# First projection placed ahead of the taps' spreading, on its own load, with z and the taps' scaling behind it

## The chip, the cores and the metric

The kernel runs on the 8 cores of one Trainium2 chip. Cores 0 to 3 work on the first image of a batch of two, cores 4 to 7 on the second; each writes a quarter of its image. The metric is the device time in microseconds of the slowest core, and of several runs the median counts. The engines are named as the profile names them: PE (TensorE, matmuls), PEld (its weight loads), DVE (VectorE), ACT (ScalarE), POOL (GpSimd) and SP (SyncE, which mostly issues DMAs). ACT issues DMAs too; those of SP travel in queue q1, those of ACT in queue q10.

## The reference, cut to what matters

Two layers follow each other, and the change lies in the start of the first. With `x` of shape (2, 96, 96, 96):

```python
def _L0_conv_ref(x, W_in, b_in, w_dw, b_dw, ...):       # called with _gn(x), added to x
    xz = jnp.einsum('bchw,ce->bhwe', x, W_in) + b_in     # 96 -> 2*192 channels
    xx, z = jnp.split(xz, 2, axis=-1)
    xc = jnp.transpose(xx, (0, 3, 1, 2))
    xc = conv_general_dilated(xc, w_dw, (1, 1), 'SAME', feature_group_count=192) + b_dw   # 3x3, per channel
    xc = silu(xc)
    ...                                                  # selective scan over 9216 positions in 4 directions
    out = yn * silu(z) @ W_out
x = x + _L0_conv_ref(_gn(x), ...)
x = x + _L1_conv_ref(_gn(x), ...)                        # a second scan layer, then a merge of four directions
```

## The kernel before

Each core holds its whole image as `xr`, 96 channels on the partitions by 9216 positions. The program has five phases between barriers of all engines: the start with the convolution (barrier 0), the scan of layer 0 (barrier 1), its normalisation and output projection (2), the scans of layer 1 (3) and the merge (4). Within a phase every engine has its own instruction list, written by hand, and semaphores connect them. Nothing is reordered by a scheduler, so an engine that waits holds back all that stands behind it in its list.

The start goes like this. SP loads the image in six pieces and then `inner`, one row of ones with a zero border (L568, the "edge", semaphore `edge_in`); it stands as channel 97 of the padded image and brings the bias in. ACT issues the loads of the constants (L892), and then the projection weights `p_wi`, 97 partitions of 192 values (L893), the taps as per-partition scalars, `taps` (L894), and the taps of the first 128 channels as one long row on one partition, `tap_row` (L895). All three of these increment the one semaphore `conv_weights_in`. DVE computes the group statistics (L1214), then normalises the upper half of the image into `p_xp` (L1239), and ACT the lower half (L913); both increment `padded_ready`.

The convolution of the 192 channels is done in two ways. PE does the first 128 channels of all image rows: `spread_taps` (L1536) copies the tap row onto 97 partitions by three matmuls against a row of ones, DVE multiplies them with `p_wi` (L1250, "the scaling of the taps"), ACT rounds the products to their high part (`taps_hi`, L971), POOL computes the low part (L770), and then the loop over 12 row groups (L1622) runs 27 matmuls for each group, for nine taps and three products of high and low parts (L1646). For each group ACT rounds the image rows (`high_rows`, L935), POOL makes their low part (L775) and ACT applies the silu (L991). DVE does the rest tap by tap: set 0 is the last 64 channels, with both image halves on 128 partitions, and set 1 is the first 128 channels of the lower image half. Its input `p_x2` comes from `project(i)` on PE (L1554): ten projections for set 0 (L1561, four matmul records each) and ten for set 1 (L1564, two records each), which use two PSUM banks in turn and which ACT copies out (`copy_projection`, L938). DVE's `add_tap` (L1255) then makes 18 instructions for set 0 and 18 for set 1 (L1260 for the first tap, L1263 for the others). Row groups 5, 7 and 10 end with `silu_part` on ACT (L930), which waits for the taps of set 0, of the lower half of set 1 and of its upper half.

The gate `z` is projected by PE in 18 chunks (`project_z`, L1545, two matmuls each, L1551 and L1552), ACT applies the silu (`silu_z`, L917), and SP stores it. Three chunks (`Z_EARLY`) come before the row groups and the others are spread over them.

PE's order in the program is spread_taps, projections 0 to 9, z chunks 0 to 2, projections 10 to 19, and then the row groups. ACT's is copies 0 to 9, silu of z chunks 0 to 2, `taps_hi`, copies 10 to 19, high_rows. A PE projection waits until the projection two before it was copied; `project_z` waits for the scaled taps (`conv_weights_ready`).

```python
            spread_taps()
            pe.wait_ge(edge_in, 16)
            pe.wait_ge(padded_ready, 2)
            for i in range(XB):
                project(i)
            for c in range(Z_EARLY):
                project_z(c)
            for i in range(XB, 2 * XB):
                project(i)
```

Of the kernel before, what the change touches and what calls it, by code (L numbers as in the profile page):

```python
# [30 lines left out]
ALU = mybir.AluOpType  # L31
# [3 lines left out]
C, H, W = 96, 96, 96  # L35
L = H * W
D = 192
# [75 lines left out]
def vmamba_then_s6(nc, x, win, wdw, wdv, v192, wxp, alog, dp, wdel, wout, w1, b1, yw, yb, wt, bm, ow, ob, const, inner,  # L113
                   pick, out):
    ctx = ExitStack()
    with ctx:
# [3 lines left out]
        def sem(name):  # L120
            return ctx.enter_context(nc.semaphore(name))
# [210 lines left out]

        conv_weights_in = sem("conv_weights_in")
# [555 lines left out]
        def _(act):  # L889
# [3 lines left out]
            act.dma_start(p_wi, win[:, 0:D]).then_inc(conv_weights_in, 16)  # L893
            act.dma_start(taps[:, :, :], wdv).then_inc(conv_weights_in, 16)  # L894
# [71 lines left out]
            for i in range(XB):  # L966
                copy_projection(i)
            for c in range(Z_EARLY):
                silu_z(c)
            act.wait_ge(conv_weights_ready, 3)  # L970
            act.copy(taps_hi, p_wa).then_inc(taps_high, 1)  # L971
            for i in range(XB, 2 * XB):
                copy_projection(i)
# [235 lines left out]
        def _(dve):  # L1209
# [36 lines left out]
            dve.wait_ge(conv_weights_in, 48)  # L1246
            for b, (first, last) in enumerate(TAP_GROUPS):
                dve.wait_ge(taps_spread, b + 1)
                spread = TAP_BANKS[b][0:C + 1, 0:(last - first) * 128].rearrange("p (t d) -> p t d", d=128)
                dve.tensor_tensor(p_wa[:, first:last, :], spread,  # L1250
                                  p_wi[:, 0:128].unsqueeze(1).broadcast_to([C + 1, last - first, 128]), ALU.mult) \
                    .then_inc(conv_weights_ready, 1)


# [11 lines left out]
            for set_ in range(2):  # L1266
                dve.wait_ge(projection_copied, XB * (set_ + 1))
                if set_ == 0:
                    for tap in range(9):
                        for half in range(2):  # L1270
                            add_tap(0, tap, half, (tap - 1) * 2 + half + 1)
                else:
                    for half in (1, 0):
                        for tap in range(9):
                            add_tap(1, tap, half, 18 + 9 * (1 - half) + tap)
# [244 lines left out]
        def _(pe):  # L1520
# [15 lines left out]
            def spread_taps():  # L1536
                pe.wait_ge(conv_weights_in, 48)
# [30 lines left out]
            spread_taps()  # L1568
            pe.wait_ge(edge_in, 16)
            pe.wait_ge(padded_ready, 2)  # L1570
            for i in range(XB):
                project(i)
            for c in range(Z_EARLY):
                project_z(c)
            for i in range(XB, 2 * XB):
                project(i)
# [405 lines left out]
```

## Time and profile before

| what | us |
|---|---|
| median of 3 runs | 2826.16 |
| fastest, slowest run | 2823.26, 2858.22 |
| the profiled execution's own time | 2847.2 |
| span of its slowest core (core 3) | 2845.4 |
| spans of all eight cores | 2802.2 to 2845.4 |

The profile is of one execution, on the core that took longest. Times in its rows are microseconds from the start of the span unless they are marked ns. A timeline row gives start, duration from the first to the last of the instructions merged in it, engine, line, operation, what is written and read, the count, and in brackets the idle time of the engine just before and what ended it. A matmul of 32-bit values leaves two records. The execution's time is 1.8 us more than the span.

### The profile page before, as it was taken

What the parts mean: (1) busy time and instruction counts of PE and PEld (TensorE: products, weight loads), DVE (VectorE), ACT (ScalarE), POOL (GpSimd) and SP (SyncE); (2) the same over time, 40 slices, a digit from 0 to 9 for tenths busy, and PEclk for the clock granted to TensorE, in tenths of its full rate; (3) what the DMA queues carried; (4) which work ended last, traced back from release to release, by engine and by line L of the source; (5) the groups of instructions that cost most, each with busy time, mean ns of one, the idle gap of its engine ahead of it and who ended that gap; (6) DMA issues with size and microseconds to landing.
All of it is one profiled execution on the core that took longest, in us unless ns stands there. A gap on an engine that the chain in (4) does not pass through costs nothing. (4 is left out here: it accounts for less than half of the span.)

```text
span 2845.4 us, 43437 instructions; the slowest of 8 cores (2802.2 to 2845.4 us)
## 1 busy us (share of the span) xinstructions
PE 2350.4 (83%) x13642; PEld 1702.7 (60%) x13642; DVE 2601.3 (91%) x2471; ACT 2341.3 (82%) x3908; POOL 2303.0 (81%) x909
## 2 busy tenths in 40 slices
PE   4988888898888888888888888887887678887599
PEld 1746666676666666666666666666665554443498
DVE  5969999999999999999999999999999977699843
ACT  3449999999999999999999999999999865477621
POOL 2349999999999999999999999999999944442310
PEclk9989999888999999999999999999999989798588
DMA  3431112111111111211112121111111259446730
GB/s 85 127 105 43 57 47 63 42 61 49 50 56 49 61 56 42 64 42 61 56 47 63 38 61 49 50 60 39 53 48 38 71 125 213 142 176 217 230 98 9
DMA packets 78970, 216.56 MB, mean 76 GB/s; under 512 B 12428, under 2 KB 17430, under 8 KB 78135
## 3 DMA queue, kind: packets, MB, share of 16 engines
q1 hardware_dynamic: 74548, 200.35, 23.3%
q0 software_dynamic: 3392, 12.98, 1.5%
q8 instruction: 112, 1.84, 0.3%
q14 instruction: 114, 0.93, 0.1%
q10 hardware_dynamic: 804, 0.46, 0.1%
HBM read 137.04 MB, written 76.71 MB: 75 GB/s over the span
## 5 line engine op out<-in xcount | busy, mean ns | idle before, releaser
L1337 DVE TENSOR_TENSOR_SCAN arena<-banks,carry,arena 128x512 f32<-128x512 f32 x1728 | 2046.8, 1263 | 18.5 <-ACT banks L1014 16.7
L804 POOL TENSOR_TENSOR arena<-arena 128x1536 f32<-128x1536 f32 x576 | 1972.5, 3482 | 0.2 <-issue 0.2
L1701 PE MATMUL banks<-cst,arena 128*128 128x128 f32 x10512 | 1361.4, 279 | 346.9 <-DVE arena L1337 171.2
L1701 PEld LDWEIGHTS banks<-cst,arena 128*128 128x128 f32 x10512 | 1179.0, 143 | 763.7 <-DVE arena L1337 575.6
L1014 ACT ACTIVATE banks<-arena,aneg 128x512 f32<-128x512 f32 x1728 | 1195.8, 692 | 106.4 <-DVE arena L1337 103.1
L1024 ACT ACTIVATE arena<-banks,cct 128x384 f32<-128x384 f32 x1152 | 651.2, 565 | 12.3 <-PE banks L1701 11.4
L1696 PE MATMUL banks<-arena,cst 128*128 128x512 f32 x612 | 319.1, 604 | 0.7 <-ACT arena L964 0.7
L783 POOL TENSOR_TENSOR arena<-arena 128x1024 f32<-128x1024 f32 x54 | 129.3, 2394 | 37.0 <-DVE arena L1299 37.0
L1434 DVE TENSOR_TENSOR_SCAN arena<-arena 128x768 f32<-128x768 f32 x66 | 118.2, 1814 | 4.7 <-DMA h_d<-arena 2.5
L1873 PE MATMUL banks<-y_hi,w 128*128 128x384 f32 x384 | 113.6, 374 | 0.0
L1617 PE MATMUL banks<-arena,wdl 97*128 97x512 f32 x216 | 112.9, 607 | 0.6 <-ACT cct L960 0.3
L1822 PE MATMUL banks<-arena,cst 128*128 128x480 f32 (+1 forms) x192 | 77.5, 566 | 40.4 <-DVE arena L1434 39.9
L824 POOL TENSOR_TENSOR arena<-arena 128x512 f32<-128x512 f32 (+1 forms) x36 | 46.0, 1299 | 75.2 <-ACT arena L1119 72.5
L1836 PE MATMUL banks<-arena 96*128 96x384 f32 x288 | 104.4, 516 | 1.8 <-DVE arena L1414 1.5
L1193 ACT CAST y_hi<-arena 128x384 fp32r<-128x384 f32 x48 | 24.6, 513 | 98.6 <-DVE arena L1490 98.1
L1263 DVE SCALAR_TENSOR_TENSOR arena<-arena,taps 128x2304 f32<-128x2304 f32 x32 | 97.2, 3074 | 0.6
L1696 PEld LDWEIGHTS banks<-arena,cst 128*128 128x128 f32 x612 | 94.0, 194 | 2.6 <-ACT arena L964 1.5
L1822 PEld LDWEIGHTS banks<-arena,cst 128*128 128x128 f32 x192 | 40.3, 275 | 78.1 <-issue 76.4
L860 POOL TENSOR_TENSOR arena<-arena 128x384 f32<-128x384 f32 x24 | 34.7, 1453 | 63.0 <-ACT arena L1141 63.0
L1490 DVE SCALAR_TENSOR_TENSOR arena<-banks,b1s,arena 128x384 f32<-128x384 f32 x48 | 29.2, 615 | 61.6 <-PE banks L1857 59.9
L1836 PEld LDWEIGHTS banks<-arena 96*128 96x128 f32 x288 | 58.0, 205 | 45.1 <-ACT arena L1141 8.2
L1155 ACT COPY arena<-arena 128x1536 f32<-128x1536 f32 x24 | 68.2, 2841 | 17.7 <-DVE arena L1434 17.7
(158 smaller groups left out, 1954.4 us busy)
## 6 DMA issues: line engine op xcount, KB each, us to landing
arena<-bc_d SPq DMA_DIRECT2D x144, 512.0 KB, 3.8
h_d<-arena SPq DMA_DIRECT2D x96, 384.0 KB, 2.4
arena<-u_d SPq DMA_DIRECT2D x36, 256.0 KB, 4.0
z_d<-arena SPq DMA_DIRECT2D x18, 256.0 KB, 2.1
u_d<-arena SPq DMA_DIRECT2D x4, 1152.0 KB, 6.0
arena<-u_d SPq DMA_DIRECT2D x36, 128.0 KB, 4.2
yf_d<-arena SPq DMA_DIRECT2D x18, 256.0 KB, 4.3
yb_d<-arena SPq DMA_DIRECT2D x18, 256.0 KB, 4.3
```

Of the source, the lines that this page charges most:

```text
L783: pool.tensor_tensor(du[:, m % 2, ks, :], dt[:, m % 2, ks, :], u_of(m, pair), ALU.mult).then_inc(du_ready, 2)
L804: pool.tensor_tensor(dbu[:, g % DBU_RING, ks, :], du[:, c % 2, ks, :], b, ALU.mult).then_inc(dBu_ready, 1)
L1014: act.activation(DA[k % 2][:, :], dt[:, c % 2, k, :], ACT.Exp, scale=aneg[:, n * KT + k:n * KT + k + 1]) \
L1024: act.activation(sc[:, use % SC_RING, :], P[b % 2][:, 0:UC], ACT.Copy, scale=cct[:, c % 3, b, n:n + 1]) \
L1337: dve.tensor_tensor_scan(h[:, g % H_RING, k, :], DA[k % 2][:, :], dbu[:, g % DBU_RING, k, :], carry[:, n, k:k + 1], ALU.mult, ALU.add).the ...
L1434: dve.tensor_tensor_scan(l_h[:, n % HRING, :], a, v, start, ALU.mult, ALU.add).then_inc(l1_scanned, 1)
L1617: pe.matmul(delta_bank(m, i)[:, :], wdl[:, i * 128:(i + 1) * 128], xd[0:97, :], start=True, stop=True) \
L1696: pe.matmul(delta_bank(m, i)[:, :], ident, part[:, i % 2, :], start=False, stop=True, skip_group_check=True) \
L1701: return pe.matmul(to, of, ident, start=first, stop=True, is_transpose=True, skip_group_check=True)
L1822: mm = pe.matmul(to[:, at:at + n_], ident, of, start=True, stop=True)
L1836: pe.matmul(bank[i % 2 * 3 + j][:, 0:R4], l_w[:, w * 128:(w + 1) * 128], xr[:, r * R4:(r + 1) * R4], start=True, stop=True).then_inc(l1_ps ...
L1873: mm = pe.matmul(bank[j][:, 0:TM], w, y, start=(n + i == 0), stop=(n == 2 * NDIR - 1 and i == 2))
```

## The change

The projection weights and the per-partition taps get semaphores of their own, so that the one that all three loads shared is left to the tap row. PE waits for the projection weights, the edge and the padded image, makes projections 0 to 9, then spreads the taps, then makes projections 10 to 19, and then z chunks 0 to 2. DVE no longer scales the taps first: it waits for the projection weights and `taps`, and scales between the first tap of set 0 and the second. ACT makes `taps_hi` behind copy 13, and the silu of the three z chunks behind copy 19.

```diff
--- before.py
+++ after.py
@@ -330,6 +330,8 @@
         z_silu = sem("z_silu")
         z_stored = [sem(f"z_stored_{q}") for q in range(2)]
 
+        projection_weights_in = sem("projection_weights_in")
+        taps_in = sem("taps_in")
         conv_weights_in = sem("conv_weights_in")
         conv_weights_ready = sem("conv_weights_ready")
         taps_spread = sem("taps_spread")
@@ -890,8 +892,8 @@
 
             for to, of in ((cst[:, :], const), (vec[:, :], v192), (wz[:, :], win[0:C, D:2 * D]), (aneg[:, :], alog)):
                 act.dma_start(to, of).then_inc(norm_weights_in, 16)
-            act.dma_start(p_wi, win[:, 0:D]).then_inc(conv_weights_in, 16)
-            act.dma_start(taps[:, :, :], wdv).then_inc(conv_weights_in, 16)
+            act.dma_start(p_wi, win[:, 0:D]).then_inc(projection_weights_in, 16)
+            act.dma_start(taps[:, :, :], wdv).then_inc(taps_in, 16)
             act.dma_start(tap_row, wdw[:, 0:128].unsqueeze(0)).then_inc(conv_weights_in, 16)
             act.wait_ge(norm_weights_in, 64)
 
@@ -965,12 +967,13 @@
 
             for i in range(XB):
                 copy_projection(i)
+            for i in range(XB, 2 * XB):
+                copy_projection(i)
+                if i == XB + 3:
+                    act.wait_ge(conv_weights_ready, 3)
+                    act.copy(taps_hi, p_wa).then_inc(taps_high, 1)
             for c in range(Z_EARLY):
                 silu_z(c)
-            act.wait_ge(conv_weights_ready, 3)
-            act.copy(taps_hi, p_wa).then_inc(taps_high, 1)
-            for i in range(XB, 2 * XB):
-                copy_projection(i)
             act.wait_ge(edge_in, 16)
             act.wait_ge(padded_ready, 2)
             high_rows(0)
@@ -1243,14 +1246,16 @@
             dve.tensor_tensor(bzs[0:64, 1:2], WB[1][0:64, 1:2], vec[0:64, 1:2], ALU.add)
             dve.drain().then_inc(z_bias, 1)
 
-            dve.wait_ge(conv_weights_in, 48)
-            for b, (first, last) in enumerate(TAP_GROUPS):
-                dve.wait_ge(taps_spread, b + 1)
-                spread = TAP_BANKS[b][0:C + 1, 0:(last - first) * 128].rearrange("p (t d) -> p t d", d=128)
-                dve.tensor_tensor(p_wa[:, first:last, :], spread,
-                                  p_wi[:, 0:128].unsqueeze(1).broadcast_to([C + 1, last - first, 128]), ALU.mult) \
-                    .then_inc(conv_weights_ready, 1)
-
+            dve.wait_ge(projection_weights_in, 16)
+            dve.wait_ge(taps_in, 16)
+
+            def scale_taps():
+                for b, (first, last) in enumerate(TAP_GROUPS):
+                    dve.wait_ge(taps_spread, b + 1)
+                    spread = TAP_BANKS[b][0:C + 1, 0:(last - first) * 128].rearrange("p (t d) -> p t d", d=128)
+                    dve.tensor_tensor(p_wa[:, first:last, :], spread,
+                                      p_wi[:, 0:128].unsqueeze(1).broadcast_to([C + 1, last - first, 128]), ALU.mult) \
+                        .then_inc(conv_weights_ready, 1)
 
             def add_tap(set_, tap, half, earlier):
                 r0, n_ = half * HH // 2, HH // 2
@@ -1269,6 +1274,8 @@
                     for tap in range(9):
                         for half in range(2):
                             add_tap(0, tap, half, (tap - 1) * 2 + half + 1)
+                        if tap == 0:
+                            scale_taps()
                 else:
                     for half in (1, 0):
                         for tap in range(9):
@@ -1534,7 +1541,7 @@
             pe.matmul(WB[1][0:64, 1:2], wz[:, 128:D], gn[:, 4:5], start=True, stop=True).then_inc(z_bias_psum, 1)
 
             def spread_taps():
-                pe.wait_ge(conv_weights_in, 48)
+                pe.wait_ge(conv_weights_in, 16)
                 pe.wait_ge(row_set, 1)
                 for (first, last), to in zip(TAP_GROUPS, TAP_BANKS):
                     pe.matmul(to[0:C + 1, 0:(last - first) * 128], one_row[0:1, 0:C + 1],
@@ -1565,15 +1572,16 @@
                                    p_xp[:, HH + row:HH + row + XR, :].rearrange("p h w -> p (h w)"), start=True, stop=True)
                 mm.then_inc(projection_psum, 1)
 
-            spread_taps()
+            pe.wait_ge(projection_weights_in, 16)
             pe.wait_ge(edge_in, 16)
             pe.wait_ge(padded_ready, 2)
             for i in range(XB):
                 project(i)
+            spread_taps()
+            for i in range(XB, 2 * XB):
+                project(i)
             for c in range(Z_EARLY):
                 project_z(c)
-            for i in range(XB, 2 * XB):
-                project(i)
 
             def folds_copied(c):
```

Line numbers of the changed kernel are 2 to 8 higher than before, depending on the place. This is what stands in a row on PE, from the bias of z to the row groups. Before (L1540 spreads the taps, L1561 and L1564 are the projections of set 0 and set 1, L1551 and L1552 are z):

```order
L1534 MATMUL banks<-gn,wz 64x1
L1540 MATMUL banks<-arena,one_row 97x512 x2
L1540 MATMUL banks<-arena,one_row 97x128
L1561 MATMUL banks<-arena 64x490 x20
L1551 MATMUL banks<-arena,wzs 128x512
L1552 MATMUL banks<-arena,wzs 64x512
...
L1564 MATMUL banks<-arena 128x490 x10
```

And after (L1568 and L1571 are the projections, L1547 spreads the taps, L1558 and L1559 are z):

```order
L1541 MATMUL banks<-gn,wz 64x1
L1568 MATMUL banks<-arena 64x490 x20
L1547 MATMUL banks<-arena,one_row 97x512 x2
L1547 MATMUL banks<-arena,one_row 97x128
L1571 MATMUL banks<-arena 128x490 x10
L1558 MATMUL banks<-arena,wzs 128x512
L1559 MATMUL banks<-arena,wzs 64x512
```

The 20 matmuls of the first projection moved ahead of the three that spread the taps, and the three z chunks went behind the second projection, where a fourth chunk, that of row group 0, follows them as it followed the second projection before.

On ACT, from the padding of the lower half to the first rounding of image rows, before (L940 copies a projection, L921 is the silu of z, L971 makes `taps_hi`, L935 rounds image rows):

```order
L913 ACTIVATE arena<-arena,gn 96x48x96
L940 COPY arena<-banks 128x490 x10
L921 ACTIVATE arena<-banks,bzs 128x512
L921 ACTIVATE arena<-banks,bzs 64x512
...
L971 CAST taps_53<-arena 97x1152
L940 COPY arena<-banks 128x490 x10
L935 CAST x_rows_hi_49<-arena 97x588
```

And after, where L942, L923, L974 and L937 are the same four:

```order
L915 ACTIVATE arena<-arena,gn 96x48x96
L942 COPY arena<-banks 128x490 x14
L974 CAST taps_53<-arena 97x1152
L942 COPY arena<-banks 128x490 x6
L923 ACTIVATE arena<-banks,bzs 128x512
L923 ACTIVATE arena<-banks,bzs 64x512
...
L937 CAST x_rows_hi_49<-arena 97x588
```

`taps_hi` moved into the second ten copies, and six activations of z now stand between the last copy and the first rounding of image rows, on which the row groups wait.

On DVE, at the start of the taps, before (L1250 scales the taps, L1260 is the first tap, L1263 the others):

```order
L1243 TENSOR_TENSOR bzs<-banks,vec 64x1
L1250 TENSOR_TENSOR arena<-banks,arena 97x512 x2
L1250 TENSOR_TENSOR arena<-banks,arena 97x128
L1260 TENSOR_SCALAR arena<-arena,taps 128x2304 x2
L1263 SCALAR_TENSOR_TENSOR arena<-arena,taps 128x2304 x16
```

And after (L1265, L1256 and L1268):

```order
L1246 TENSOR_TENSOR bzs<-banks,vec 64x1
L1265 TENSOR_SCALAR arena<-arena,taps 128x2304 x2
L1256 TENSOR_TENSOR arena<-banks,arena 97x512 x2
L1256 TENSOR_TENSOR arena<-banks,arena 97x128
L1268 SCALAR_TENSOR_TENSOR arena<-arena,taps 128x2304 x16
```

The three instructions of the scaling moved behind the two of the first tap.

## Rows read from the trace of the kernel before

**Rows 1.** The page: its first line, and the chain that ended last, by engine

```profile
span 2845.4 us, 43437 instructions; the slowest of 8 cores (2802.2 to 2845.4 us)
...
PE 10%; DVE 7%; POOL 6%; ACT 5%; issue 4%; DMA 3%; DVEq 0%; SPq 0%; ACTq 0%; POOLq 0%
```

**Rows 2.** Timeline, PE, 36 to 71 us, from the tap row to the row groups

```profile
36.12 4.15 PE L1540 MATMUL banks<-arena,one_row 1*97 1x512 f32 x6 [8.44 <-DMA arena<-in_wdw]
40.20 10.59 PE L1561 MATMUL banks<-arena 97*64 97x490 f32 x40
50.72 1.12 PE L1551 MATMUL banks<-arena,wzs 96*128 96x512 f32 x2
...
56.89 1.91 PE L1564 MATMUL banks<-arena 97*128 97x490 f32 x4
59.81 7.15 PE L1564 MATMUL banks<-arena 97*128 97x490 f32 x16 [1.01 <-ACT arena L940]
...
70.57 0.45 PE L1646 MATMUL banks<-x_rows_hi,taps 97*128 97x384 f32 x1 [1.74 <-POOL x_rows_lo L775]
```

**Rows 3.** Timeline, ACT, 122 to 139 us, row group 7 and its silu_part

```profile
134.97 1.26 ACT L921 ACTIVATE arena<-banks,bzs 128x512 f32<-128x512 f32 x2 [11.27 <-DMA z_d<-arena]
...
136.59 2.21 ACT L930 ACTIVATE arena<-arena,vec 128x2304 f32<-128x2304 f32 x1
```

**Rows 4.** Timeline, DVE: the scaling, the first tap, set 0, and the first tap of the last half

```profile
39.88 0.89 DVE L1250 TENSOR_TENSOR arena<-banks,arena 97x512 f32<-97x512 f32 x2 [0.94 <-PE banks L1540]
...
51.44 2.75 DVE L1260 TENSOR_SCALAR arena<-arena,taps 128x2304 f32<-128x2304 f32 x2 [10.67 <-ACT arena L940]
...
54.10 48.91 DVE L1263 SCALAR_TENSOR_TENSOR arena<-arena,taps 128x2304 f32<-128x2304 f32 x16
...
133.42 1.42 DVE L1260 TENSOR_SCALAR arena<-arena,taps 128x2304 f32<-128x2304 f32 x1
```

**Rows 5.** Timeline, ACT: the issues of the three loads, and the padding

```profile
3.34 0.66 ACTq L893 DMA_DIRECT2D arena<-in_win  x1
4.03 17.11 ACTq L894 DMA_DIRECT2D taps<-in_wdv  x1
...
21.18 1.18 ACTq L895 DMA_DIRECT2D arena<-in_wdw  x1
...
27.23 4.24 ACT L913 ACTIVATE arena<-arena,gn 96x4608 f32<-96x4608 f32 x1
```

**Rows 6.** DMA packets of all queues by size, 20 to 24 us

```profile
DMA packets 256, 0.16 MB, mean 40 GB/s; under 512 B 204, under 2 KB 235, under 8 KB 255
```

**Rows 7.** Queue q10 (packets, MB, share) in 24.5:31.5, 31.5:34, 34:34.5, 34.5:35.4, 35.4:36

```profile
q10 hardware_dynamic: 47, 0.04, 1.5%
...
q10 hardware_dynamic: 16, 0.01, 1.4%
...
q10 hardware_dynamic: 4, 0.00, 0.9%
...
q10 hardware_dynamic: 7, 0.00, 0.6%
...
q10 hardware_dynamic: 2, 0.00, 0.4%
```

**Rows 8.** Timeline, ACT, 43 to 68 us: copies, a silu of z, taps_hi, the first rounding

```profile
43.78 0.57 ACT L940 COPY arena<-banks 128x490 f32<-128x490 f32 x1 [1.07 <-PE banks L1561]
44.88 0.57 ACT L940 COPY arena<-banks 128x490 f32<-128x490 f32 x1 [0.53 <-PE banks L1561]
...
57.00 1.26 ACT L921 ACTIVATE arena<-banks,bzs 128x512 f32<-128x512 f32 x2 [0.80 <-PE banks L1552]
58.16 1.14 ACT L971 CAST taps<-arena 97x1152 fp32r<-97x1152 f32 x1
...
67.47 1.27 ACT L935 CAST x_rows_hi<-arena 97x588 fp32r<-97x588 f32 x2
```

**Rows 9.** Granted clock, 36 to 40 us (PE, PEld, DVE, ACT, POOL busy; PEclk; DMA)

```profile
36.00:40.00 4.00, 3.88 (x6) 1.51 (x6) 0.81 (x2) 0.00 (x0) 0.00 (x0) 1.00 0.23 45
```

**Rows 10.** Timeline, PE, the same first projection on core 2

```profile
33.98 4.15 PE L1540 MATMUL banks<-arena,one_row 1*97 1x512 f32 x6 [7.70 <-DMA arena<-in_wdw]
38.06 11.54 PE L1561 MATMUL banks<-arena 97*64 97x490 f32 x40
```

## The prediction

> **What bounds the kernel now.** I read the page first. The span is 2845.4 us, and the chain that ended last is spread thin: no engine holds more than 10% of it [rows 1]. A change of a microsecond at the start can't be seen in that list, so I read the timelines of the engines one after another and asked at each wait what came last. The reader is to see in PE's timeline that PE stands idle for 8.44 us until 36.12, on the load of the tap row, although its next 40 records are projections that don't need that row [rows 2]. That idle time is what the change can attack. Everything ahead of 36.12 stays, and all phases behind the convolution stay word for word. The question is how much earlier the stretch from 36.12 to the end of the convolution can lie.
>
> Two chains run through that stretch. PE, ACT and POOL go through the row groups, which start at 70.57 when POOL has made the first low rows [rows 2]. DVE adds its taps from 51.44 on without a gap [rows 4]. I looked for the place where they meet. In row group 7 ACT waits until 134.97 for a store of z to land, and applies `silu_part` at 136.59 [rows 3]. The half that this silu needs was finished before DVE began its next half at 133.42 [rows 4]. So at the closest place DVE is 3.2 us ahead, and the row groups set the end of the phase. A gain for DVE alone is worth nothing; what counts is by how much 70.57 moves.
>
> **When the first projection can start.** It now needs three things: the padded image, the edge and the projection weights. The padding on ACT ends at 27.23 + 4.24 = 31.47 [rows 5]. The edge is one row of 38 KB and the only load at that time with a packet above 8 KB (an image row of a piece has 6 KB); of the 256 packets from 20 to 24 us just one is above 8 KB [rows 6], so it is in by 24. The weights are issued at 3.34, long before the tap row at 21.18 [rows 5], and by that alone they should be early. The packets of ACT's queue say otherwise. From 24.5 to 31.5 us it moves 47 packets and 0.04 MB, which is some 770 bytes each, one row of `p_wi` (192 values of 4 bytes = 768), one every 0.15 us. From 31.5 to 34 there are 16 more of the same size (0.01 MB), from 34 to 34.5 another 4, and only then the small ones, 7 and 2 with next to no bytes, which are the rest of `taps` and of the tap row [rows 7]. So the 97 rows of `p_wi` trickle in one by one, and the last lands between 34.0 and 34.5. I take 34.4. PE started at 36.12 with the last two packets behind 35.4, some 0.3 us after the row was in, so I take 34.7 for its new start. That is 1.4 us earlier, not the 4.5 us that the padding would allow (36.12 - 31.6). The tap row was issued as the last of the three and came in right behind the weights.
>
> A rule of the Trainium skill says the same from the other side (DMA: Bandwidth & Descriptors, section "Why a DMA increments its semaphore by 16 and not by 1"): a hardware-issued transfer is spread over the largest number of engines up to 16 that divides its slowest dimension, and 97 is a prime, so one engine carries the whole load. With 96 partitions it would be 16 engines, and by that reading the weights would be in long before the padding and the gain would be the 4.5 us; with 97 it is the 1.4. The trace agrees with 97: one packet every 0.15 us [rows 7].
>
> **PE from its start to the end of spreading and first ten.** Before, these take 50.72 - 36.12 = 14.60 us [rows 2]. They ran at two speeds: the spreading took 4.1 us for six records, and ACT's copies follow each other after 1.6 us at first and after 1.1 from 43.78 to 44.88 [rows 8], then faster, since 8 later projections take 7.15, or 0.88 each [rows 2]. So for about 7.9 us after its first matmul PE worked at half its speed, although the granted clock of that stretch is shown as 1.00, the level of 2.4 GHz [rows 9]; before that PE had been idle for 8.44 us. The same matmuls in another order, after about the same idle time, take the same sum if the slow stretch is as long as before: 14.6. The projections then get the slow part and the spreading the fast one: ten projections are 7.9 / 1.65 = 4.8 slow ones and 5.2 fast ones at 0.86, together 12.3, and the spreading 4.1 / 2 = 2.1 instead of 4.1. Sum 14.4 to 14.6; I take 14.6, and PE is through both at 34.7 + 14.6 = 49.3, against 50.72. Gain so far 1.4.
>
> **From there to the row groups.** Before: three chunks of z from 50.72 to 56.89 (6.17), then ten projections with their copies until ACT rounds the first image rows at 67.47 (10.58) [rows 2, 8], together 16.75. In these ten PE lost 1.01 us [rows 2] because ACT had a silu (57.00) and `taps_hi` (58.16, 1.14 us) ahead of copy 10 [rows 8]. After: ten projections at 0.86 = 8.6, plus what `taps_hi` behind copy 13 costs. Two banks cover one copy of lateness: the copy of projection 14 comes 1.1 us late, PE is ahead by about 0.5, so 0.6. That makes 9.2. Then 6.17 for z. Then ACT must make the silu of chunk 2 before it rounds the rows: 0.11 behind PE's end (56.89 to 57.00) and 1.16 until the next instruction (57.00 to 58.16) [rows 8], together 1.3. Sum 9.2 + 6.2 + 1.3 = 16.7 against 16.75. So the move of z costs what the freed copies give: 0.1 gained at most. The row groups then start 1.5 us earlier, at 69.1 instead of 70.57, since POOL's part (67.47 to 70.57, 3.1 us) isn't touched. Bounds of this part: 1.0 gained, if `taps_hi` hides wholly and the silu overlaps, and 1.3 lost, if the scaling on DVE comes late and ACT waits with all the copies behind it.
>
> **DVE.** The first tap starts 0.72 us behind PE's tenth projection (50.72 to 51.44): 34.7 + 12.3 + 0.7 = 47.7. It takes 2.66 (51.44 to 54.10), until 50.4. The spreading ends at 49.3, so the scaling doesn't wait; its three instructions are 0.7 + 0.89 [rows 4], until 52.0. The other taps start there, 2.1 us before 54.10. ACT wants `taps_hi` behind copy 13, which is at 49.3 + 4 x 0.86 + 0.6 = 53.3, so the scaled taps are in time by 1.3 us, and PE's wait for them ahead of z (`conv_weights_ready`) is long over. What the scaling cost before was nothing, it lay in an idle time of 10.67 us [rows 4]; now it costs DVE 1.6, hidden by its lead of 3.2 + 2.1 - 1.5 = 3.8 us at row group 7.
>
> **What stays.** The stall of ACT before 134.97 moves with the row groups, because the large store that the z store queues behind is issued by the `silu_part` of row group 5. Queues: SP has its stores of z chunks 0 to 2 later and in the same order, and ACT's three DMAs are issued as before. The new semaphores add no instruction that takes time. All that is later in the program follows barrier 0 and moves by the same amount.
>
> **The sum.** 1.4 + 0.1 = 1.5 us off 2847.2, the profiled execution's own time: 2845.7. The median of the runs is 2826.16, 21 us below that execution; the part in question has nothing that stretches with it, so I take the same 1.5 us off: 2824.7. That is 0.05%. A measurement of this kernel tells a change of about 2% from none (the three runs alone are 35 us apart), so the forecast is no change that can be seen.
>
> **Rivals.**
> (a) The weights are early. Then the padding sets the start, 31.6, and the whole chain lies 4.5 + 0.1 = 4.6 us earlier: 2821.6. For it speaks that the load is issued at 3.34 and is on a semaphore of its own. Against it speak the packets of q10 [rows 7]. Chance 0.1.
> (b) Nothing is left: the weights land with the tap row, or the 1.5 us are taken up at the z store or at barrier 0, where loads must land that don't depend on when they were issued. Time 2826.2. Chance 0.2.
> (c) Slower, because PE stays slow for longer. Each us that the slow stretch is longer costs 0.5. The whole chain hangs on the first ten projections now in the slow part. Core 2 took 11.54 for the first projection where core 3 took 10.59 with the same spreading ahead of it [rows 10, 2], so the length of the slow stretch varies by some 2 us from core to core. From 3.0 us more (1.5 / 0.5) the change loses. If spreading and all ten run slow, they take 4.1 + 16.5 = 20.6 instead of 14.6, and the sum is 6.0 - 1.5 = 4.5 us slower: 2830.7. Against it: core 2 was only about 1 us slower than core 3, not 3. Chance 0.1. The Trainium skill (TensorE: Matmul & The Clock Gate, section "Part 1: The HAM clock gate (the "warmup" mystery)") says that an idle array works at 1.2 GHz until it has been kept busy, and that the number of slow matmuls differs from run to run; the trace shows the slow records but no lower granted clock for them [rows 9].
> My forecast has 0.6.
>
> **How the numbers follow.** The cases run from 4.6 us faster to 4.5 us slower, 2821.6 to 2830.7. The bounds of the second part add 1.0 and 1.4. More than all this is the scatter of the runs: 2823.26, 2826.16 and 2858.22, and the profiled one 2847.2. A median of a few runs rarely takes the highest but may well lie 10 to 15 above the lowest. So I give 2814 to 2841. No case reaches 2% (56 us) on either side, so "within 2%" gets 0.98 and each side 0.01, for what no case has.
>
> **What would show it.** In the profile after, PE's first projection should follow an idle time of about 7 us that ends by the load of the weights at 34.7 (right), or at 31.6 by the padding (rival a). The spreading should take about 2.1 us. The first matmul of the row groups should start about 1.5 us earlier against PE's start of the span, near 69, if the image pieces land as in this execution; DVE's first tap at about 47.7, and its other taps at 52. In row group 7 ACT should still be held by a z store and not by DVE. PE idle in the second projection for more than 1 us, or a wait of ACT's `taps_hi` for DVE, would show the second part wrong. A start of the row groups behind 70.6 would make the whole wrong.

## The result, and the profile after

The changed kernel takes 2858.77 us (median of 22 runs, 2852.41 to 2884.14), the kernel before beside it 2827.01 (22 runs, 2817.88 to 2859.57). The ratio is 1.0119, with a 95% interval of 1.0095 to 1.0142: the change costs about 32 us, where 1.5 us of gain were forecast. In some executions the four cores of one half of the chip work at a lower clock: the clearest of these are left out of the ratios, and ends of stages are compared on cores 4 to 7, as cores 0 to 3 had the lower clock (0.946 against 0.967) in the profile of the kernel before.

The profiled execution took 2854.96 us. The page of the kernel after, its first line and its chain by engine:

```profile
span 2853.2 us, 43437 instructions; the slowest of 8 cores (2835.0 to 2853.2 us)
...
ACT 18%; PE 14%; issue 13%; POOL 12%; DVE 9%; DMA 3%; DVEq 0%; SPq 0%; ACTq 0%; POOLq 0%
```

The chain holds more of the span than before [rows 1], ACT 18% and POOL 12% in place of 5% and 6%, but it doesn't name the place. The timelines do. PE of the kernel after, core 7 (start, duration, engine, line, operation, in brackets the idle time and its end):

```profile
33.41 10.99 PE L1568 MATMUL banks<-arena 97*64 97x490 f32 x40 [7.16 <-DMA arena<-in_win]
44.33 2.17 PE L1547 MATMUL banks<-arena,one_row 1*97 1x512 f32 x6
46.43 5.41 PE L1571 MATMUL banks<-arena 97*128 97x490 f32 x12
52.27 3.66 PE L1571 MATMUL banks<-arena 97*128 97x490 f32 x8 [0.43 <-ACT arena L942]
55.77 1.02 PE L1558 MATMUL banks<-arena,wzs 96*128 96x512 f32 x2
...
93.08 2.07 PE L1558 MATMUL banks<-arena,wzs 96*128 96x512 f32 x2 [31.17 <-POOL taps L772]
...
96.98 0.69 PE L1654 MATMUL banks<-x_rows_hi,taps 97*128 97x384 f32 x1
```

The start goes in the order forecast. PE begins with the first projection, released by its weights on all eight cores, then spreads the taps in 2.17 us, makes the second ten and z. Then it stands for 31.17 us, until `L772` on POOL is done. That line is `taps_lo`, the low part of the scaled taps (L770 before). The timeline of POOL, first of the kernel before, core 3:

```profile
59.38 4.87 POOL L770 TENSOR_TENSOR taps<-arena,taps 97x1152 fp32r<-97x1152 f32 x1 [50.40 <-ACT taps L971]
68.23 6.00 POOL L775 TENSOR_TENSOR x_rows_lo<-arena,x_rows_hi 97x588 fp32r<-97x588 f32 x2 [3.98 <-ACT x_rows_hi L935]
...
85.33 1.44 POOL L775 TENSOR_TENSOR x_rows_lo<-arena,x_rows_hi 97x588 fp32r<-97x588 f32 x1 [4.83 <-ACT x_rows_hi L935]
92.26 3.28 POOL L775 TENSOR_TENSOR x_rows_lo<-arena,x_rows_hi 97x588 fp32r<-97x588 f32 x1 [5.49 <-ACT x_rows_hi L935]
```

And the timelines of POOL, ACT and DVE of the kernel after, core 7:

```profile
51.83 41.20 POOL L772 TENSOR_TENSOR taps<-arena,taps 97x1152 fp32r<-97x1152 f32 x1 [42.85 <-ACT taps L974]
92.99 2.82 POOL L777 TENSOR_TENSOR x_rows_lo<-arena,x_rows_hi 97x588 fp32r<-97x588 f32 x2
...
50.59 1.16 ACT L974 CAST taps<-arena 97x1152 fp32r<-97x1152 f32 x1
...
63.10 1.25 ACT L937 CAST x_rows_hi<-arena 97x588 fp32r<-97x588 f32 x2
97.09 1.25 ACT L923 ACTIVATE arena<-banks,bzs 128x512 f32<-128x512 f32 x2 [32.73 <-PE banks L1559]
...
45.16 2.75 DVE L1265 TENSOR_SCALAR arena<-arena,taps 128x2304 f32<-128x2304 f32 x2 [17.13 <-ACT arena L942]
47.82 1.48 DVE L1256 TENSOR_TENSOR arena<-banks,arena 97x512 f32<-97x512 f32 x3
49.22 40.54 DVE L1268 SCALAR_TENSOR_TENSOR arena<-arena,taps 128x2304 f32<-128x2304 f32 x16
...
90.00 0.55 DVE L1287 TENSOR_SCALAR wdl<-wdl 97x768 f32<-97x768 f32 x1
90.47 2.58 DVE L1288 TENSOR_TENSOR dps<-dps 128x4 f32<-128x4 f32 x1
...
201.25 0.43 DVE L1312 TENSOR_SCALAR arena<-arena 128x512 f32<-128x512 f32 x1 [52.84 <-ACT arena L1003]
```

The same subtraction of the same 97x1152 values took 4.87 us before on all eight cores and takes 37.96 to 41.20 now. It ends at 93.03, 3.3 us behind the 16 taps of set 0 (89.76). By then DVE has come to small set-up instructions, and one of them on 128x4 values takes 2.58 us, from 90.47 to 93.05, where it took 0.15 before. If POOL's work takes the 2.66 us that it takes in e4 below, it began at about 90.4 (an estimate), behind the taps and beside these small instructions. The taps themselves ran undisturbed: 40.54 for 16, or 2.53 each, against 48.91, or 3.06 each, before [rows 4]. So POOL got nothing while DVE gave nothing away. Before, DVE paid 8.4 us over the same 16 instructions and POOL had its work done between them. The durations of the taps in the kernel before, core 3 (shortest, median and longest in ns), show the price: most take 2.61 us, and the one beside `taps_lo` 4.98.

```profile
L1263 DVE SCALAR_TENSOR_TENSOR arena<-arena,taps x32: 2605/2619/4980, 54.1 to 156.6; 128x2304 f32<-128x2304 f32 x32
```

The row groups start 27.2 us later in the mean over the cores (69.49 before, 96.72 after: first L1646 and L1654 of each). DVE's first correction behind the convolution, which I take as the end of this phase, comes at 202.8 in place of 175.1 on cores 4 to 7, 27.6 us later. That is most of the 32, and the interval of the ratio reaches down to 27. DVE's last scan instruction of layer 0, at 2327.1 in place of 2301.0, has still 26.1 of it. What more there is arises behind that scan, where the span goes on for 520 us in place of 511, with a mean granted clock of 0.83 in place of 0.86 from 2330 to 2800 us. This is one execution of each; why it differs is open.

### The profile page after: what moved, and what is told of

It is laid out like the page before. It is cut to its first block, busy times and chain, and to the rows that moved or that the text cites. A ratio compares the mean times of both kernels' runs of the same rounds, so it can differ in the third digit from the quotient of the medians.

```text
span 2853.2 us, 43437 instructions; the slowest of 8 cores (2835.0 to 2853.2 us)
## 1 busy us (share of the span) xinstructions
PE 2307.9 (81%) x13642; PEld 1665.1 (58%) x13642; DVE 2593.9 (91%) x2471; ACT 2341.8 (82%) x3908; POOL 2328.2 (82%) x909
## 4 chain that ended last, share of the span: by engine, by line
ACT 18%; PE 14%; issue 13%; POOL 12%; DVE 9%; DMA 3%; DVEq 0%; SPq 0%; ACTq 0%; POOLq 0%
POOL arena L806 10%; ACT banks L1017 8%; ACT arena L1027 6%; DVE arena L1344 5%; PE banks L1709 5%; PE banks L1881 4%; PE banks L1704 2%; DVE arena L1441 2%; DMA x_d<-arena 1%; DVE arena L1332 1%; DMA arena<-yb_d 1%; ACT arena L1003 1%; PE banks L1865 1%; ACT arena L966 1%; PE banks L1780 1%
## 5 line engine op out<-in xcount | busy, mean ns | idle before, releaser
L1709 PE MATMUL banks<-cst,arena 128*128 128x128 f32 x10512 | 1345.4, 276 | 363.3 <-DVE arena L1344 178.0
L1709 PEld LDWEIGHTS banks<-cst,arena 128*128 128x128 f32 x10512 | 1160.3, 141 | 778.9 <-DVE arena L1344 594.6
L1881 PE MATMUL banks<-y_hi,w 128*128 128x384 f32 x384 | 104.6, 345 | 7.1 <-issue 7.1
L1196 ACT CAST y_hi<-arena 128x384 fp32r<-128x384 f32 x48 | 24.5, 513 | 94.8 <-DVE arena L1497 91.8
L1268 DVE SCALAR_TENSOR_TENSOR arena<-arena,taps 128x2304 f32<-128x2304 f32 x32 | 87.8, 2781 | 0.6
L1830 PEld LDWEIGHTS banks<-arena,cst 128*128 128x128 f32 x192 | 37.4, 254 | 76.3 <-issue 75.4
```

Of the source, the lines that this page charges most:

```text
L1709: return pe.matmul(to, of, ident, start=first, stop=True, is_transpose=True, skip_group_check=True)
L1830: mm = pe.matmul(to[:, at:at + n_], ident, of, start=True, stop=True)
L1881: mm = pe.matmul(bank[j][:, 0:TM], w, y, start=(n + i == 0), stop=(n == 2 * NDIR - 1 and i == 2))
```

## The experiments

The first theories on why POOL got no turn: (A) it is what DVE does last before the run of taps, because before the change a `tensor_scalar` stood there and now the scaling does; (B) it is the new timing of PE and ACT; (C) it is that DVE no longer pauses between the scaling and the taps, where before it idled for 10.67 us [rows 4]. In the durations below, "POOL" is that of `taps_lo` on the eight cores. A total without a ratio is that of one run, and of such a run I read the durations of instructions and not the total.

**Scaling first, everything else as after.**

```diff
+            scale_taps()
             for set_ in range(2):
...
-                        if tap == 0:
-                            scale_taps()
```

> The changed kernel with the scaling of the taps put back ahead of the first tap on DVE (PE's and ACT's new order, the new loads' semaphores stay). Theory A (order on DVE: POOL gets its turn only where the last thing DVE did ahead of the run of taps was the first tap, a tensor_scalar, and not the scaling): POOL's taps_lo takes 5 us, as before, not 41; row groups start about 1.4 us earlier than before, time 2822 to 2828, ratio to before 0.998 to 1.001. Theory B (POOL is shut out because its request now comes at another time, or because of what PE and ACT do meanwhile): taps_lo still takes 38 to 41 us, time about 2855, ratio 1.010 to 1.014.

POOL 40.0 to 41.8. Time 2864.8 against 2834.86, ratio 1.0092 (1.0060 to 1.0124). The same timelines, core 3:

```profile
51.98 41.76 POOL L772 TENSOR_TENSOR taps<-arena,taps 97x1152 fp32r<-97x1152 f32 x1 [43.00 <-ACT taps L974]
...
45.71 1.64 DVE L1256 TENSOR_TENSOR arena<-banks,arena 97x512 f32<-97x512 f32 x3 [17.48 <-PE banks L1546]
47.27 2.74 DVE L1265 TENSOR_SCALAR arena<-arena,taps 128x2304 f32<-128x2304 f32 x2
49.92 40.55 DVE L1268 SCALAR_TENSOR_TENSOR arena<-arena,taps 128x2304 f32<-128x2304 f32 x16
```

DVE has its old order back, with both `tensor_scalar` of the first tap ahead of the run, and POOL starves all the same. A falls.

**Scaling between the two halves of the first tap.**

```diff
-                        if tap == 0:
-                            scale_taps()
+                            if tap == 0 and half == 0:
+                                scale_taps()
```

> The changed kernel with the scaling placed between the two halves of the first tap on DVE, so that one tensor_scalar of 128x2304 stands between the scaling and the run of other taps. Theory A: the tensor_scalar behind the scaling is enough, taps_lo takes 5 us, time 2822 to 2828, ratio 0.998 to 1.001. Theory B: request time and all else are as in the changed kernel, so taps_lo takes 38 to 41 us and the ratio is 1.010 to 1.014.

POOL 39.6 to 41.2; 2864.6 against 2834.86, ratio 1.0086 (1.0056 to 1.0116). Here one `tensor_scalar` is last: the same.

**The kernel before, with only DVE's scaling moved behind the first tap.** PE and ACT keep their order.

```diff
-            for b, (first, last) in enumerate(TAP_GROUPS):
...
+            def scale_taps():
...
+                        if tap == 0:
+                            scale_taps()
```

> The kernel before with one edit alone: on DVE the scaling moved behind the first tap. PE and ACT keep the order of before and all loads share their semaphore. Theory A: taps_lo takes about 35 to 41 us (until DVE is through set 0), time 25 to 35 us over before (2850 to 2862). Theory B: taps_lo takes 5 us; the scaled taps come some 5 us later than before and hold z up, so at most 5 us slower than before (2827 to 2833).

POOL 29.4 on every core, though it asks only at 69.25 (core 3). The total is 2879.48. The move on DVE alone is enough, so B falls: PE spreads first here, as before.

**After, with DVE made to pause behind the scaling.** In e4 by a drain of its own pipeline, in f3 by a wait for its own last increment.

```diff
                         if tap == 0:
                             scale_taps()
+                            dve.drain()                            # e4 and v1
+                            dve.wait_ge(conv_weights_ready, 3)     # f3, in place of the drain
```

> The changed kernel with a drain on DVE between the scaling and the other taps. Theory A (kind of the last instruction): a drain is no tensor_scalar, taps_lo stays at 38 to 41 us, time about 2855. Theory C (POOL is shut out because the taps follow the scaling without a gap, so DVE never lets go): the drain lets it in, or at least opens the run, and taps_lo takes 5 us, time 2822 to 2828.

> The changed kernel, with DVE waiting for the semaphore of its own third scaling instruction ahead of the other taps, in place of the drain of e4_drain. Theory C1 or C2 with 'any gap clears it': taps_lo takes 3 to 5 us, time within 8 us of before, as e4_drain. If only a drain clears it: taps_lo takes 38 to 41 us and the time is about 30 us over before.

POOL 2.66 to 2.79 with the drain, 2.61 to 3.55 with the wait; the totals are 2842.76 and 2852.59. Core 3 with the drain:

```profile
52.04 2.66 POOL L772 TENSOR_TENSOR taps<-arena,taps 97x1152 fp32r<-97x1152 f32 x1 [43.06 <-ACT taps L974]
64.06 5.65 POOL L777 TENSOR_TENSOR x_rows_lo<-arena,x_rows_hi 97x588 fp32r<-97x588 f32 x2 [9.36 <-ACT x_rows_hi L937]
...
48.03 1.48 DVE L1256 TENSOR_TENSOR arena<-banks,arena 97x512 f32<-97x512 f32 x3
49.61 48.87 DVE L1268 SCALAR_TENSOR_TENSOR arena<-arena,taps 128x2304 f32<-128x2304 f32 x16
```

The pause is small: the taps begin at 49.61, 0.1 us behind the end of the scaling at 49.51, where they overlapped it by 0.08 in the kernel after. DVE's 16 taps take 48.87 again, as before [rows 4]. All that PE and ACT do is that of the kernel after, so this excludes B from the other side. C holds so far: the idle time between the scaling and the taps is what let POOL in.

**The kernel before, with one small instruction directly ahead of the first tap, behind the idle time.** The product is not used by anything. f1 reads PSUM and SBUF, f2 only SBUF, g2 is a `tensor_scalar`, g1 is two instructions of 96x48. f1 also lets PE wait for the first tap before the row groups, since it reads one of their banks. They tell apart whether the PSUM input counts, the form with two inputs, or an odd number of instructions. The lines of g1 and the wait of f1 are not shown.

```diff
                 if set_ == 0:
+                    dve.tensor_tensor(carry.rearrange("p n k -> p (n k)")[0:C, :], wzs[:, 0:N * KT], wz[:, 0:N * KT], ALU.mult)        # f2
+                    dve.tensor_tensor(carry.rearrange("p n k -> p (n k)")[0:C, :], bank[0][0:C, 0:N * KT], wz[:, 0:N * KT], ALU.mult)  # f1
+                    dve.tensor_scalar(carry.rearrange("p n k -> p (n k)")[0:C, :], wz[:, 0:N * KT], 2.0, None, ALU.mult)               # g2
```

> The kernel before, with nothing moved and one small extra tensor_tensor of 96x96 with one input in PSUM and one in SBUF directly ahead of DVE's first tap (its result is thrown away; it carries the wait, so that the taps follow it without a gap). Theory C1 (a tensor_tensor that reads PSUM and runs into the taps without a gap leaves POOL shut out until DVE's run ends): taps_lo on POOL takes about 30 to 35 us (until DVE is through set 0 at about 103), time 20 to 30 us over before. Theory D (it needs what the changed kernel alone has: its timing, or the three instructions of the real scaling with their semaphores): taps_lo takes 5 us as before, time within 3 us of before.

> As f1_psum_ahead, but both inputs of the small extra tensor_tensor are in SBUF. Theory C1 (the PSUM input matters): taps_lo takes 5 us, time as before. Theory C2 (any instruction of another kind than the taps that runs into them does it): taps_lo takes 30 to 35 us, time 20 to 30 us over before.

> The kernel before with one small extra tensor_scalar (96x96, one input) directly ahead of DVE's first tap. Theory P: 3 instructions ahead of the run, odd, so taps_lo takes 38 to 39 us and the time is 15 to 30 us over before. Theory K: no two-input instruction ahead of the run but what the kernel before had, so taps_lo takes 5 us and the time is as before.

> The kernel before with two small extra tensor_tensors (96x48, both inputs in SBUF, results thrown away) directly ahead of DVE's first tap, where f2_sbuf_ahead had one. Theory P (parity: POOL is shut out if an odd number of instructions stands between DVE's last gap and the run of the other taps; 2 before, 3 in f1 and f2, 5 in the changed kernel, e1, e2 and e3): 4 is even, taps_lo takes 5 us, time as before. Theory K (kind: an instruction with two inputs and of another shape that runs into the taps shuts POOL out, in whatever number): taps_lo takes 38 to 39 us, time 15 to 30 us over before.

POOL 38.7 in f1 and f2, 37.4 to 38.7 in g2, 37.5 to 38.8 in g1; the totals are 2862.62, 2864.41, 2876.15 and 2892.61, against 2849.09 for the first two and 2832.05 for the others. DVE and POOL of f2, core 3:

```profile
50.47 0.25 DVE L1269 TENSOR_TENSOR carry<-wzs,wz 96x96 f32<-96x96 f32 x1 [11.74 <-ACT arena L940]
50.64 2.74 DVE L1260 TENSOR_SCALAR arena<-arena,taps 128x2304 f32<-128x2304 f32 x2
53.30 40.55 DVE L1263 SCALAR_TENSOR_TENSOR arena<-arena,taps 128x2304 f32<-128x2304 f32 x16
...
58.41 38.70 POOL L770 TENSOR_TENSOR taps<-arena,taps 97x1152 fp32r<-97x1152 f32 x1 [49.44 <-ACT taps L971]
```

With an instruction of 0.25 us, over 7.7 us before POOL asks and with two others between it and the run, POOL stands for 38.7 us. Whether it reads PSUM, whether it has one input or two, and whether there is one or there are two makes no difference. None of these four touches the change itself, so they also show the effect in the kernel before.

**After, with the drain in the middle of the run, behind tap 4.**

```diff
+                        if tap == 4:
+                            dve.drain()
```

> The changed kernel with the drain behind tap 4 of set 0, that is in the middle of the run of taps. If it is a state of DVE's run that a gap clears: POOL, which asks at about 52, is let in at the drain, at about 49 + 8 x 2.53 = 69, so taps_lo takes 17 to 20 us and the row groups start some 8 to 12 us later than before, time 5 to 15 us over before. If POOL's wait is of another kind, for instance one that is decided when POOL asks: taps_lo takes 38 to 41 us as in the changed kernel.

POOL 16.9 to 20.2 by core; the total is 2834.26, against 2849.09. Core 3 has it from 50.17 to 70.34, and the row groups start at 74.30 there. The gap ends the starving when it comes, not only when it stands ahead of the run.

**Drain moved ahead of the third, the second or the first scaling instruction of after,** so that one, two or three of them stand between the gap and the taps. In the kernel before two instructions (the first tap) stood between the gap and the run; in every starved one so far it was three or more, the first tap counted. Such a count would explain all of them too, and h1 and h2 stay below it.

```diff
                 for b, (first, last) in enumerate(TAP_GROUPS):
+                    if b == 2:      # h1; b == 1 in h2, b == 0 in h3
+                        dve.drain()
```

> The changed kernel with a drain on DVE ahead of the third of the three scaling instructions, so that one tensor_tensor stands between the gap and the run of taps. Theory N (three or more instructions between gap and run shut POOL out, fewer don't): taps_lo takes 2.6 to 5 us. Theory S (any instruction other than the first tap between gap and run shuts it out): taps_lo takes 38 to 41 us.

> The changed kernel with the drain ahead of the second scaling instruction: two tensor_tensors between gap and run. Theory N: taps_lo takes 2.6 to 5 us. Theory S: 38 to 41 us.

> The changed kernel with the drain ahead of the first scaling instruction: three tensor_tensors between gap and run. Theory N and theory S: taps_lo takes 38 to 41 us. If it takes 2.6 to 5 us, both are wrong and what counts is more than four instructions, or the first tap and the scaling in one run.

POOL 39.0 to 41.4, 39.0 to 41.4 and 38.1 to 41.4; the totals are 2877.86, 2872.2 and 2849.97, against 2850.64. The gaps are there: in h1 the three scaling instructions take 1.67 us from the first to the last in place of 1.48. One scaling instruction behind the gap is enough, so the count falls.

What is left of C is a description that fits the 14 kernels of these runs (v1 below is e4 again) and the two of the change, on all cores. POOL is let in between taps when DVE's stream since its last gap held only taps. It is shut out until the next gap, or the end of the run, when that stream also held one of the short instructions.

**After with the drain, timed, and with the weights' load split.** The second is a test of the load: 97 rows in one load against 96 rows and one row. PE and DVE then wait for both loads (32 in place of 16, not shown).

```diff
-            act.dma_start(p_wi, win[:, 0:D]).then_inc(projection_weights_in, 16)
+            act.dma_start(p_wi[0:C, :], win[0:C, 0:D]).then_inc(projection_weights_in, 16)
+            act.dma_start(p_wi[C:C + 1, :], win[C:C + 1, 0:D]).then_inc(projection_weights_in, 16)
```

> The changed kernel with the drain of e4_drain, now timed. If the shut-out POOL is the whole of the loss, what is left is the forecast of the change, some 1 to 5 us faster than before: row groups start at about 65 to 66 (from the one look of e4_drain, where rows_lo starts at 64.1 against 68.2 before), so ratio 0.997 to 1.001. If something else of the change costs time too, the ratio is above 1.002.

> v1_drain, with the load of the projection weights cut in two: 96 partitions, and the one row of the bias by itself. If the 97 partitions are what makes the load slow, the weights are in well before the padding ends, PE's first projection starts at the end of the padding, some 2.5 to 3.5 us after PE's bias matmuls instead of some 7, the row groups start 2.5 to 3.5 us earlier than in v1_drain, ratio to before 0.996 to 0.999. If the load is slow because of what it queues behind, PE still starts on it at the same time and the ratio is that of v1_drain.

The drain alone: 2845.54 us (10 runs, 2820.0 to 2859.41), ratio 0.9986 (0.9930 to 1.0043). With the split load too: 2829.43 (10 runs, 2815.88 to 2854.12), ratio 0.9973 (0.9924 to 1.0023). The kernel before beside them took 2832.05. PE of the first, then of the second, core 0:

```profile
32.11 11.72 PE L1569 MATMUL banks<-arena 97*64 97x490 f32 x40 [6.69 <-DMA arena<-in_win]
...
65.27 0.44 PE L1655 MATMUL banks<-x_rows_hi,taps 97*128 97x384 f32 x1 [1.87 <-POOL x_rows_lo L777]
```

```profile
29.31 11.58 PE L1570 MATMUL banks<-arena 97*64 97x490 f32 x40 [3.93 <-ACT arena L916]
...
62.33 0.48 PE L1656 MATMUL banks<-x_rows_hi,taps 97*128 97x384 f32 x1 [1.88 <-POOL x_rows_lo L777]
```

With the load split, the padding on ACT releases PE and no longer the weights. In the mean over the eight cores PE's first matmul of this stretch starts at 34.72 before (there the spreading), at 32.77 with the drain and at 30.23 with the split load. On cores 4 to 7 the row groups start at 69.1, 65.7 and 64.2, and the phase ends at 175.1, 169.6 and 168.7. So both versions are ahead of the kernel before at each of these points, by 5.6 and 6.5 us at the end of the phase. The split load's row groups are 1.5 us ahead of the other's, less than the 2.5 to 3.5 expected, and at the last scan instruction of layer 0 both stand at 2295.1, 5.8 us ahead of before. Behind it the span takes 522 and 523 us in place of 511, at a mean granted clock of 0.83 in place of 0.86. Both intervals of the whole time include 1, so no gain over the kernel before is shown. Against the changed kernel both are faster, since their intervals lie below its own: with POOL let in, the loss is gone.

## Why the prediction was wrong

Forecast were 2824.7 us, with a range of 2814 to 2841; measured were 2858.77, and in place of a gain of 1.5 us came a loss of about 32. That it stayed within 2%, to which 0.98 was given, holds at 1.2%, but not for the reasons stated. The failed step is one half sentence, "since POOL's part (67.47 to 70.57, 3.1 us) isn't touched", with its twin on DVE, that the moved scaling "costs DVE 1.6, hidden". I priced each moved instruction by its own duration and by who waits for it. I put no term on what its new place does to another engine that works beside DVE, and `taps_lo`, 4.87 us in POOL's timeline, stood in no row and in no rival. In place of the 3.1 us without a wait, POOL stood for 38 to 41 us until DVE's 16 taps were over, and the row groups started 27 us later. The trace of before already showed the two engines waiting for each other: the same low rows of 97x588 took POOL 1.44 us at 85.33 and 3.28 at 92.26. `taps_lo` takes 1.8 times what it takes when DVE gives way at once (2.66 in e4). The idle time of 10.67 us [rows 4] was read only as room in which the scaling was free.

By its steps:

- **The start.** Forecast 34.7 on core 3 by the weights' load, 1.4 us earlier. It is that load in the trace, at 33.35 on core 3, and 1.8 us earlier in the mean over the cores (34.72 to 32.93). The packets of ACT's queue [rows 7] had been read rightly as to what comes last, and rival (a), weights early, is out. v2 shows the other end of that weighing: with 96 rows in one load the padding sets the start, 4.5 us ahead of before (34.72 to 30.23). That is the gain that the prediction worked out beside the Trainium skill's rule (DMA: Bandwidth & Descriptors, section "Why a DMA increments its semaphore by 16 and not by 1").
- **The slow stretch of PE.** Forecast 12.3 and 2.1 for the first ten and the spreading, 14.6 with rounding; measured from start to start of the next 13.0 on core 7 (33.41 to 46.43) and 13.75 on core 0 of v1 (32.11 to 45.86). That the spreading would fall into the fast part came out (2.17, on seven of eight cores). The first ten took 10.6 to 11.9 us over the cores and not 12.3, so rival (c), a longer slow part, is out.
- **Second ten and z.** Forecast 9.2, 6.2 and 1.3; measured 9.34 (46.43 to 55.77), then 7.33 until ACT rounds the image rows (55.77 to 63.10), together 16.7 as in the sum. `taps_hi` cost PE 0.43, where 0.6 were taken. The loss that this part might bring is given once as 1.3 and once as 1.4; neither came.
- **The row groups.** Forecast 69.1, measured 96.56 on core 3. With the one gap put back (v1) they start 3.4 us earlier than before on cores 4 to 7; the forecast was 1.5. So without the shut-out the sum was 1.9 short there, and the whole time shows no gain that can be told from none.
- **DVE.** First tap forecast at 47.7, measured at 45.16 on core 7 and 44.73 on core 3. The taps took 2.53 and not 3.06 us, and DVE was never the bound.
- **No rival had it.** (b) and (c) were slower or equal by other ways. The range ended 18 us below the result, because its upper end came from the scatter of the runs and not from any cost of the two engines meeting.

The Trainium skill had the warning. SBUF — State Buffer, section "Who interferes with whom", says that a DVE instruction with two SBUF inputs contends with a GpSimd instruction that reads SBUF, and that whoever issues first gets the shared pair of SBUF ports for the whole instruction. The taps have two SBUF inputs and `taps_lo` reads SBUF. By that rule POOL would wait for one tap at most, 2.5 us, and the trace of before agrees (4.87 against 2.66). The trace of after doesn't: POOL waited until the last of the 16 was over. That the ports of the two engines are what is locked is inferred, no run here shows it; the runs show who was held up, and by what stream.

Open is why. All instructions that shut POOL out are short and lie on 96 or 97 partitions, and the taps are long and on 128. Whether size, partitions or a difference in how DVE takes up instructions without a gap decides was not tried. The later low rows, next to set 1, were let in, and there the trace of after has gaps: each tap of set 1 waits for the one before it, and on core 7 the first two start at 97.80 and 99.25, 0.12 us and 0.03 us behind the end of what stands before them. That these gaps are the reason was not tried. What the span loses or gains behind the scan of layer 0 stays open too.

## What to carry to other kernels

An idle time on DVE is not only time to save: if POOL works on SBUF beside a long DVE stream, a gap of 0.1 us can be what lets it in. So look in the profile for a POOL instruction that already takes longer than alone, and forecast what it does when DVE's stream has no gap. Where a move makes DVE's stream run through, a `drain` or a wait on its own last increment ahead of the long run costs a tenth of a microsecond, and here it brought POOL's 41 us down to 2.7, for which DVE paid 8.3 us over its 16 taps. And the load of 97 rows, split into 96 and one, no longer set the start of PE: 2.5 us at its first projection, of which the whole time shows nothing.

## What the runs showed of the hardware that was not expected

- POOL's subtraction of 97x1152 values takes 2.66 us when let in at once, 4.87 in the kernel before, and up to 41.20 beside a stream of 16 DVE taps without a gap, which it outlasts by 3.3 us.
- DVE pays for the turns: 16 taps take 48.9 us when POOL gets in and 40.5 when it doesn't; the tap beside `taps_lo` takes 4.98 in place of 2.61.
- One DVE instruction of 0.21 to 0.26 us ahead of the stream decides between the two (f1, f2, g2), and so does a gap of 0.1 us (e4, f3). A gap in the middle ends the wait there: 16.9 to 20.2 in place of 38.0 to 41.2.
